# Depthwise filters as sixteen-tile products on TensorE, stores moved behind the shift rows, and a scan whose outputs are begun ahead of it

## The chip, the core and the metric

The kernel runs on one core of a Trainium2 chip, as one launch. The metric is the device time of one execution in microseconds; the time before is the median of two runs.

## What is computed

Four blocks follow each other, each with a residual sum and a layer norm over 128 features, on 2 x 1024 tokens: an attention with 8 heads of 16, a gated feed-forward net with 512 hidden features, a delta-rule attention, and a feed-forward net with weights of +1 and -1. All tensors are float32. The change touches the first and, above all, the third block:

```python
# block 1: scores are q k^T / 4 with 8 heads of 16 for q and k; v has 128 columns a head
p = softmax(einsum('bhsd,bhtd->bhst', q, k) / sqrt(dk));  att = einsum('bhst,bhtd->bhsd', p, v)
out = att.reshape(S, B, D, H).sum(-1).reshape(B, S, D)

# block 3, with q, k, v = silu(causal depthwise convolution of 4 taps), 4 heads of 32
T = inv(eye + tril((k * beta) @ k^T, -1))          # for each chunk of 32 tokens
u, w = T @ (v * beta), T @ (k * beta)
for each chunk i:                                   # 32 chunks, in order
    attn = where(tri, q_i @ k_i^T, 0)
    u_i = u_i - w_i @ S
    o_i = q_i @ S + attn @ u_i
    S = S + k_i^T @ u_i
local_short = causal_dwconv(v, fir_short)           # 3 taps
local_long = causal_dwconv(v, fir_long)             # 31 taps
local_mix = p[..., 0] * v + p[..., 1] * local_short + p[..., 2] * local_long
o = w_global * delta_out + (1 - w_global) * local_mix
o = o * rsqrt(mean(o * o) + eps) * rms_w;  out = o @ Wo
```

## The kernel before

Each block of the net is one block of the program, with a barrier between two. Every engine has a program of its own there, written out in order; semaphores connect them, and no engine overtakes itself. `ps` is PSUM, 8 banks of 128 x 512; tokens stand in 4 groups of 512 (`GROUPS`, two for each batch `b`).

**Block 1, the attention.** For each head, 48 rows of q and k (each split in high and low parts) are stored to DRAM (`q_scratch`, `k_scratch`, `store_rows`, L190) and come back as stacks in `qst` and `kst` (`load_stacks`, L200). A head has two units `u` of four steps. In step `4u + j` TensorE makes scores for row maxima (`row_scores`, L609, L610), VectorE reduces them (`nmx`, L517), GpSimd splits them (`nsplit`), TensorE turns them to rows (L618), ScalarE copies these to `shift_sb` (L327), and SyncE's `load_shift` (L214) writes them by DMA as two more rows of `qst`. With them the scores come out shifted (L630, five steps after the shift was made), ScalarE takes exponentials into one of six buffers `prob` (L333), and two steps later TensorE multiplies them with the values (`pv`, L645) into one bank, which VectorE's `fold` (L524, L528) empties after each head; the next head's first product waits for that. SyncE's order: stores of the first rows, stacks 0 and 1, the other rows of groups 0 and 1, stacks 2 and 3, all rows of groups 2 and 3, and then a loop over heads with shifts, later stacks and the weights of block 2.

**Block 3, the delta rule.** A loop over the groups makes the convolutions as products (L1488 to L1490), the gates, the norms of q and k, and the triangles: for each chunk and head 32 x 32 products of k with k and of k with q (`triangles`, L1547). `low` is the lower triangle, its inverse is made column by column by `invert` (L1065, L1067): batch 0 on GpSimd, batch 1 on VectorE. The results go to DRAM and come back transposed as `tT` (L1055, L1057). Behind the loop TensorE makes 8 of the 31 taps of the long filter as 128 x 128 diagonal products (`FIR_PE`, L1580), ScalarE copies them to `long_` (L1424), and VectorE adds the other 23 taps for both batches (`fir`, L1164), 4 of them ahead of `transitions(0)`, 5 ahead of `transitions(1)` and 37 behind it; GpSimd makes the short filter (L1331 to L1334). For each batch TensorE then makes u and w (L1607), ScalarE copies them (L1428), and TensorE the transitions (L1590, 64 columns) and the input terms (L1590, 32 columns, copied by L1432 to `bc`). Then come the parts of the outputs that need only a chunk's own u (L1637), for both batches. The scan has 32 steps: TensorE writes the input term into a bank with a 128 x 128 identity (L1652), adds eight 32 x 32 products with the state (L1679), ScalarE copies the state (L1436), and the outputs of a chunk follow one chunk later (L1647). In the last eight steps TensorE also turns the filtered values to tokens (L1664); VectorE weighs them (`local`, L1236), GpSimd adds them to `vtok` (L1358, L1360). Then come the blends (`blend_global`, L1241, L1245), the norm and the last product.

## Time and profile before

| | us |
|---|---|
| median of two runs (733.6, 735.64) | 734.62 |
| the profiled execution | 737.62 |
| its span, first to last instruction | 735.9 |
| TensorE busy in the span | 575.4 (78%) |
| VectorE busy | 466.5 (63%) |
| ScalarE busy | 313.8 (43%) |
| GpSimd busy | 196.5 (27%) |

The profile is one execution; times in it count from its first instruction. A busy share is a mean over four blocks of different kinds, so it does not say what a wait is worth: that is read from the stretch where the wait stands and from what was late there. PE is TensorE's products, PEld its weight loads, DVE is VectorE, ACT ScalarE, POOL GpSimd, SPq the order in which SyncE issues DMAs. A float32 product shows as two records. A bracket at the end of a row of the timeline gives the idle time of that engine ahead of the row and who ended it; "issue" there means that the engine waited for nothing that the profile shows.

### The profile page before, as it was taken

The numbers are of one execution on the slowest core, as the hardware profiler recorded it, in microseconds if no ns is written. First come the engines' busy times: TensorE is split into PE (matmuls) and PEld (weight loads), VectorE is DVE, ScalarE is ACT, GpSimd is POOL, SyncE is SP. The second block draws the span as 40 slices with busy tenths as digits, with TensorE's granted clock in tenths as the row PEclk, the third lists the DMA queues.
The fourth block names the chain that finished last, engine by engine and source line by source line (L and its number), as shares of the span: only waits on it lengthen the run. The fifth ranks groups of instructions, "written<-read, shape, count | busy, mean of one in ns | idle before, by whom it ended". The sixth has DMA issues, their size and how long they took to land. (4 is left out here: it accounts for less than half of the span.)

```text
span 735.9 us, 18597 instructions
## 1 busy us (share of the span) xinstructions
PE 575.4 (78%) x7986; PEld 393.6 (53%) x7986; DVE 466.5 (63%) x780; ACT 313.8 (43%) x584; POOL 196.5 (27%) x345
## 2 busy tenths in 40 slices
PE   5829999999999499999894888869634479644994
PEld 2404555555555367777673666634423468533873
DVE  6645999899883343535332233468998799655474
ACT  3205778787788256455552444430101011121441
POOL 6000112445441400000001011798960000515011
PEclk9755999999999699999998899969956755556998
DMA  3991663642400000000000100211203000000001
GB/s 105 232 261 42 140 148 73 126 97 52 89 4 4 0 1 0 1 0 1 1 0 1 30 2 2 61 26 33 59 4 59 6 4 4 3 0 0 1 16 43
DMA packets 37448, 31.79 MB, mean 43 GB/s; under 512 B 22245, under 2 KB 28901, under 8 KB 37366
## 3 DMA queue, kind: packets, MB, share of 16 engines
q1 hardware_dynamic: 36374, 30.08, 17.7%
q8 instruction: 63, 1.03, 0.6%
q10 hardware_dynamic: 992, 0.53, 0.4%
q14 instruction: 19, 0.16, 0.1%
HBM read 20.83 MB, written 9.44 MB: 41 GB/s over the span
## 5 line engine op out<-in xcount | busy, mean ns | idle before, releaser
L517 DVE TENSOR_REDUCE nmx<-ps 128x1 f32<-128x1024 f32 x128 | 155.5, 1219 | 36.1 <-PE ps L610 34.9
L333 ACT ACTIVATE prob<-ps 128x512 f32<-128x512 f32 x256 | 138.5, 595 | 50.6 <-PE ps L630 49.8
L645 PE MATMUL ps<-prob,vp 128*32 128x128 f32 x2048 | 84.4, 284 | 7.5 <-ACT prob L333 7.4
L630 PE MATMUL ps<-qst,kst 50*128 50x512 f32 x256 | 74.2, 512 | 12.2 <-DMA qst<-shift_sb 12.2
L645 PEld LDWEIGHTS ps<-prob,vp 128*32 128x32 f32 x2048 | 49.7, 111 | 55.2 <-issue 29.1
L791 DVE TENSOR_TENSOR h_lo<-hf,h_hi 128x512 fp32r<-128x512 f32 x48 | 33.1, 690 | 59.7 <-ACT h_hi L726 59.3
L842 PE MATMUL ps<-h_hi,w_lo 128*128 128x512 f32 x144 | 58.9, 409 | 4.1 <-DVE h_lo L791 3.7
L1164 DVE SCALAR_TENSOR_TENSOR long_<-vpad,fir_l,long_ 128x1024 f32<-128x1024 f32 x46 | 59.0, 1284 | 1.5
L609 PE MATMUL ps<-kst,qst 48*128 48x512 f32 x128 | 54.5, 429 | 4.7 <-DVE nmx L517 3.1
L844 PE MATMUL ps<-h_hi,w_hi 128*128 128x512 f32 x144 | 57.0, 396 | 0.0
L843 PE MATMUL ps<-h_lo,w_hi 128*128 128x512 f32 x144 | 56.8, 394 | 0.0
L610 PE MATMUL ps<-kst,qst 48*128 48x512 f32 x128 | 54.6, 429 | 0.0
L630 PEld LDWEIGHTS ps<-qst,kst 50*128 50x128 f32 x256 | 31.1, 188 | 38.1 <-issue 19.8
L725 ACT ACTIVATE hf<-ps,ffn_scale 128x512 f32<-128x512 f32 x32 | 22.1, 690 | 45.8 <-PE ps L844 45.8
L752 POOL TENSOR_SCALAR rs<-mv 128x4 f32<-128x4 f32 x8 | 1.8, 227 | 143.8 <-DVE mv L769 143.8
L374 POOL CAST nsplit<-nmx 128x4 fp32r<-128x4 f32 x32 | 6.0, 187 | 126.3 <-DVE nmx L517 123.6
L842 PEld LDWEIGHTS ps<-h_hi,w_lo 128*128 128x128 f32 x144 | 27.0, 188 | 16.7 <-DVE h_lo L791 11.1
L1809 DVE SCALAR_TENSOR_TENSOR h_lo<-ps,h_hi 128x512 fp32r<-128x512 f32 x32 | 21.0, 685 | 18.7 <-ACT h_hi L1760 18.7
L1580 PE MATMUL ps<-vpad,fir_diag 128*128 128x512 f32 x64 | 30.7, 643 | 0.7 <-issue 0.7
L609 PEld LDWEIGHTS ps<-kst,qst 48*128 48x128 f32 x128 | 25.1, 198 | 10.1 <-DVE nmx L517 7.3
L844 PEld LDWEIGHTS ps<-h_hi,w_hi 128*128 128x128 f32 x144 | 27.0, 188 | 6.5
L843 PEld LDWEIGHTS ps<-h_lo,w_hi 128*128 128x128 f32 x144 | 27.1, 188 | 5.7
(251 smaller groups left out, 1177.8 us busy)
## 6 DMA issues: line engine op xcount, KB each, us to landing
qst<-q_scratch SPq DMA_DIRECT2D x31, 192.0 KB, 4.4
kst<-k_scratch SPq DMA_DIRECT2D x31, 192.0 KB, 4.8
w_raw<-L_ffn_h_w SPq DMA_DIRECT2D x8, 256.0 KB, 3.8
X<-L_attn_x SPq DMA_DIRECT2D x4, 256.0 KB, 5.3
q_scratch<-w_hi SPq DMA_DIRECT2D x2, 512.0 KB, 8.9
k_scratch<-w_lo SPq DMA_DIRECT2D x2, 512.0 KB, 9.7
qst<-shift_sb SPq DMA_DIRECT2D x64, 4.0 KB
low_dram<-low SPq DMA_DIRECT2D x8, 128.0 KB, 3.1
```

What stands on the lines that cost most here:

```text
L333: nc.scalar.activation(prob[:, n % PROBS, GT * (t % 2):GT * (t % 2) + GT], ps[:, RINGB + i % RING, :], ACT.Exp, scale=SCORE_SCALE).then_in ...
L517: nc.vector.tensor_reduce(nmx[:, u % 2, j:j + 1], pair, AX.X, ALU.max, negate=True).then_inc(max_done, 1)
L609: nc.tensor.matmul(ps[:, bank, :], qst[0:48, p, P * k:P * k + P], kst[0:48, p, 0:GT], start=True, stop=True)
L610: nc.tensor.matmul(ps[:, bank + 1, :], qst[64:112, p, P * k:P * k + P], kst[64:112, p, GT:S], start=True, stop=True).then_inc(max_psum, 1)
L630: nc.tensor.matmul(ps[:, RINGB + i % RING, :], kst[r:r + 50, p, P * t:P * t + P], half_of(qst[r:r + 50, p, :], u % 2), start=True, stop=Tr ...
L645: last = nc.tensor.matmul(ps[32 * j:32 * j + 32, PVB, P * half:P * half + P], vp[:, h, t, :], prob[:, n % PROBS, c:c + P], start=(t == 0), ...
L791: nc.vector.tensor_tensor(h_lo[:, layer, o, :], hf[:, o, :], h_hi[:, layer, o, :].bitcast(F32), ALU.subtract).then_inc(lo_ready, 1)
L842: nc.tensor.matmul(out, wl, xh, start=start, stop=False)
L843: nc.tensor.matmul(out, wh, xl, start=False, stop=False)
L844: return nc.tensor.matmul(out, wh, xh, start=False, stop=stop)
L1164: ins = nc.vector.scalar_tensor_tensor(long_[:, b], vpad[:, b, t:t + S], fir_l[:, t:t + 1], long_[:, b], ALU.mult, ALU.add)
L1580: last = nc.tensor.matmul(ps[:, g, :], fir_diag[:, t, :], vpad[:, g // 2, off + t:off + t + GT], start=(t == 0), stop=(t == FIR_PE - 1))
```

## The change

Block 1: the stores of groups 2 and 3 and stacks 2 and 3 go into the loop over heads, the first shift stands ahead of them, and the weights of block 2 come one head later. The first product with the values of each head (`u` even, `m` 0) goes one step later.

Block 3: q and k lie side by side in one tensor `kq`, and a triangle's two products are one of 64 columns. Both filters are made by TensorE: for each tap sixteen products of a 32 x 32 diagonal with 512 columns, one for each of 4 heads (row group, and bank) and 4 token groups (column group). ScalarE copies the sums, TensorE turns them to tokens, ScalarE copies them again, VectorE weighs them in place. GpSimd makes the diagonals at the start. For each batch the input terms now come first, then the transitions, and behind these the outputs' own-chunk parts of that batch. In the scan VectorE adds the input term while it reads the state from PSUM; the first step is a copy.

```diff
         def pv_step(u, m):
-            return score_step(u, m) + PV_LAG
+            return score_step(u, m) + PV_LAG + (u % 2 == 0 and m == 0)
...
-            load_stacks(2)
-            load_stacks(3)
-            store_rows(2, all_rows, splits_stored[2])
-            store_rows(3, all_rows, splits_stored[3])
...
             for h in range(NH):
                 load_shift(2 * h)
-                if 1 <= h < 5:
-                    load_ffn_weights(3 * h - 3)
-                if h >= 1 and h + 3 < NH:
+                if h == 0:
+                    load_stacks(2)
+                if h in (1, 2):
+                    store_k(1 + h, all_rows, splits_stored[1 + h])
+                if 2 <= h < 6:
+                    load_ffn_weights(3 * h - 6)
+                if h + 3 < NH:
                     load_stacks(h + 3)
                 load_shift(2 * h + 1)
-                if 1 <= h < 5:
-                    load_ffn_weights(3 * h - 2)
-                    load_ffn_weights(3 * h - 1)
+                if h in (0, 1):
+                    store_q(2 + h, all_rows, splits_stored[2 + h])
+                if 2 <= h < 6:
+                    load_ffn_weights(3 * h - 5)
+                    load_ffn_weights(3 * h - 4)
```

```diff
-                for other, col in ((ks, 0), (qs, 128)):
-                    for n in range(4):
-                        for i in range(16):
...
-                                last = nc.tensor.matmul(ps[32 * c:32 * c + 32, 4 + h, o:o + 32], ks[f, chunk(4 * g + n, c)],
-                                                        other[f, chunk(4 * g + n, c)], start=True, stop=True)
+                for n in range(4):
+                    for i in range(16):
+                        h, c = i % 4, (i + i // 4) % 4
+                        f, t = slice(32 * h, 32 * h + 32), chunk(4 * g + n, c)
+                        last = nc.tensor.matmul(ps[32 * c:32 * c + 32, 4 + h, 64 * n:64 * n + 64], ks[f, t],
+                                                kq[f, :, t], start=True, stop=True)
...
+            def filter_values(k):
+
+                for t in range((FIRL, FIRS)[k]):
+                    for i in range(16):
+                        h, g = i % 4, (i + i // 4) % 4
+                        f = slice(32 * h, 32 * h + 32)
+                        off = GT * (g % 2) + (0, FIRL - FIRS)[k] + t
+                        last = nc.tensor.matmul(ps[32 * g:32 * g + 32, 4 * k + h, :], fir_diag[f, (0, FIRL)[k] + t, :], vpad[f, g // 2, off:off + GT],
+                                                start=(t == 0), stop=(t == (FIRL, FIRS)[k] - 1), skip_group_check=True)
+                last.then_inc(fir_psum, 1)
+
+            def filtered_to_tokens(k):
+                for h in range(4):
+                    pe.wait_ge(fir_copied, 4 * k + h + 1)
+                    for n in range(4):
+                        last = nc.tensor.transpose(ps[:, 4 * k + h, P * n:P * n + P], filtered[:, k, h, P * n:P * n + P], ident[:])
+                    last.then_inc(fir_tok_psum, 1)
...
-            for g in range(GROUPS):
-                off = GT * (g % 2)
-                for t in range(FIR_PE):
-                    last = nc.tensor.matmul(ps[:, g, :], fir_diag[:, t, :], vpad[:, g // 2, off + t:off + t + GT], start=(t == 0), stop=(t == FIR_PE - 1))
-                last.then_inc(fir_psum, 1)
+            pe.wait_ge(gates_biased, GROUPS)
+            filter_values(0)
+            pe.wait_ge(att_ready, GROUPS)
+            filter_values(1)
+            filtered_to_tokens(0)
+            filtered_to_tokens(1)
...
+            pe.wait_ge(fir_tok_ready, 8)
+            for b in range(B):
+
+                pe.wait_ge(inv_in[b], 16)
...
+                last.then_inc(uw_psum, 1)
+
+                pe.wait_ge(uw_ready, b + 1)
+                per_chunk(32, lambda r, n, h: ka[r, 8 * b + n, h, 0, :], lambda r, n, h: uw(b, r, n, h)[:, 0:32],
+                          lambda n, c: (c, 32 * n)).then_inc(b_psum, 1)
+                pe.wait_ge(b_ready, b + 1)
+                per_chunk(64, lambda r, n, h: uw(b, r, n, h)[:, 32:64], lambda r, n, h: ka[r, 8 * b + n, h].rearrange("p a e -> p (a e)"),
+                          lambda n, c: (c, 64 * n)).then_inc(mg_psum, 1)
+                begin_outputs(b)
...
-            input_term(0)
-            for j in range(32):
+            for j in range(1, 32):
...
-                        last = nc.tensor.matmul(ps[f, j % 2, C * b:C * b + C], mt[f, b, c, n, :], state[f, j, b, :], start=False, stop=True,
-                                                skip_group_check=True)
+                        last = nc.tensor.matmul(ps[f, j % 2, C * b:C * b + C], mt[f, b, c, n, :], state[f, j, b, :], start=True, stop=True)
...
-                if j + 1 < 32:
-                    input_term(j + 1)
-                if j >= 24:
-                    filters_to_tokens(j - 24)
```

VectorE (`weigh` multiplies the filtered values by their mixing weights) and GpSimd:

```diff
-            fir(0, FIR_PE, FIR_PE + 4)
+            dve.wait_ge(fir_tok_ready, 8)
+            weigh(0)
+            weigh(1)
             transitions(0)
-            fir(0, FIR_PE + 4, FIR_PE + 9)
+            weigh(2)
+            weigh(3)
             transitions(1)
-            fir(0, FIR_PE + 9, FIRL, done=True)
-            fir(1, FIR_PE, FIRL, done=True)
+            dve.wait_ge(b_ready, B)
+            for j in range(32):
+                added = bc[:, :, j % 4, j // 4, :]
+                if j == 0:
+                    nc.vector.tensor_copy(state[:, 1], added).then_inc(state_ready, 1)
                 else:
+                    dve.wait_ge(state_psum, j)
+                    nc.vector.tensor_tensor(state[:, j + 1], ps[:, j % 2, 0:B * C].rearrange("p (b e) -> p b e", b=B), added,
+                                            ALU.add).then_inc(state_ready, 1)
...
+            nc.gpsimd.tensor_tensor(fir_diag[:, 0:FIRL, :], eye.broadcast_to([P, FIRL, C]),
+                                    fir_l[:].rearrange("p (t o) -> p t o", o=1).broadcast_to([P, FIRL, C]), ALU.mult)
...
-            for b in range(B):
-                pool.wait_ge(silu_done, 6 * b + 6)
-                for t in range(FIRS):
...
-                    link(nc.gpsimd.tensor_tensor(tapped, src, tap, ALU.mult))
-                    ins = nc.gpsimd.tensor_tensor(short[:, b], short[:, b], tapped, ALU.add)
```

How SyncE's order of DMAs stands before, in block 1, where the first shifts (`qst<-shift_sb`) are sent (`w_hi` and `w_lo` hold the split q and k of groups 2 and 3):

```order
L211 DMA qst<-q_scratch 48x1024
L212 DMA kst<-k_scratch 48x1024
L194 DMA q_scratch<-w_hi 128x2x512
L195 DMA q_scratch<-w_hi 128x512
L197 DMA k_scratch<-w_lo 128x2x512
L198 DMA k_scratch<-w_lo 128x512
L194 DMA q_scratch<-w_hi 128x2x512
L195 DMA q_scratch<-w_hi 128x512
L197 DMA k_scratch<-w_lo 128x2x512
L198 DMA k_scratch<-w_lo 128x512
L217 DMA qst<-shift_sb 2x4x128 x6
```

And SyncE's order at the same place now, from the last store of group 1 to the first store of group 2:

```order
L200 DMA k_scratch<-ksp 96x512
L223 DMA qst<-shift_sb 2x4x128 x2
L217 DMA qst<-q_scratch 48x1024
L218 DMA kst<-k_scratch 48x1024
L217 DMA qst<-q_scratch 48x1024
L218 DMA kst<-k_scratch 48x1024
L217 DMA qst<-q_scratch 48x1024
L218 DMA kst<-k_scratch 48x1024
L217 DMA qst<-q_scratch 48x1024
L218 DMA kst<-k_scratch 48x1024
L223 DMA qst<-shift_sb 2x4x128 x2
L193 DMA q_scratch<-w_hi 128x2x512
```

The first shift has moved from behind stacks 2 and 3 and eight stores to ahead of them all, the second from behind the stores to ahead of them.

TensorE's order before, in block 3, from the last turning of k (`ident,ks`) to the first steps of the scan (`mt` is the transitions, `prep` holds the input terms):

```order
L1527 MATMUL ps<-ident,ks 128x128 x4
L1580 MATMUL ps<-vpad,fir_diag 128x512 x32
L1607 MATMUL ps<-vk,tT 32x64 x128
L1590 MATMUL ps<-ka,inv_flat 32x64 x128
L1590 MATMUL ps<-inv_flat,ka 32x32 x128
L1607 MATMUL ps<-vk,tT 32x64 x128
L1590 MATMUL ps<-ka,inv_flat 32x64 x128
L1590 MATMUL ps<-inv_flat,ka 32x32 x128
L1637 MATMUL ps<-inv_flat,ka 32x32 x256
L1652 MATMUL ps<-prep,ident 128x64
L1679 MATMUL ps<-state,mt 32x32 x8
L1652 MATMUL ps<-prep,ident 128x64
```

TensorE's order at the same place now:

```order
L1512 MATMUL ps<-ident,kq 128x128 x4
L1563 MATMUL ps<-vpad,fir_diag 32x512 x544
L1571 MATMUL ps<-ident,filtered 128x128 x32
L1619 MATMUL ps<-vk,tT 32x64 x128
L1591 MATMUL ps<-inv_flat,ka 32x32 x128
L1591 MATMUL ps<-ka,inv_flat 32x64 x128
L1603 MATMUL ps<-inv_flat,ka 32x32 x128
L1619 MATMUL ps<-vk,tT 32x64 x128
L1591 MATMUL ps<-inv_flat,ka 32x32 x128
L1591 MATMUL ps<-ka,inv_flat 32x64 x128
L1603 MATMUL ps<-inv_flat,ka 32x32 x128
L1651 MATMUL ps<-state,mt 32x32 x32
```

The 32 products of the filter have become 544 and the 32 turnings come here, each batch's own-chunk parts (L1603) stand behind its transitions, and the input products of the scan are gone.

## Rows read from the trace of the kernel before

**Rows 1.** Stretches: length; busy PE, PEld, DVE, ACT, POOL; clock; DMA share, GB/s.

```profile
44.00:56.40 12.40, 0.22 (x1) 0.00 (x0) 1.33 (x2) 0.26 (x1) 0.00 (x0) 0.50 0.99 307
...
596.00:622.00 26.00, 26.00 (x772) 21.51 (x775) 25.28 (x21) 5.11 (x24) 0.00 (x0) 0.50 0.02 4
```

**Rows 2.** Timeline of TensorE, first shifted scores: start, length, line, operation, idle before.

```profile
56.44 0.80 PE L630 MATMUL ps<-qst,kst 50*128 50x512 f32 x2 [12.22 <-DMA qst<-shift_sb]
```

**Rows 3.** Timeline of SyncE's issues: first load of stack 2, first shifts.

```profile
38.44 0.30 SPq L211 DMA_DIRECT2D qst<-q_scratch  x1
...
46.35 18.79 SPq L217 DMA_DIRECT2D qst<-shift_sb  x6
```

**Rows 4.** Timeline of ScalarE: the first shift rows.

```profile
38.74 0.26 ACT L327 CAST shift_sb<-ps 8x128 fp32r<-8x128 f32 x1 [4.26 <-PE ps L618]
```

**Rows 5.** Waits: engine, line, waited for, us in total, times, longest.

```profile
PE ps L645 <- ACT prob L333: 7.4, 15, 0.5
```

**Rows 6.** Timeline of TensorE: products with the values, 16 records and 32.

```profile
237.79 0.64 PE L645 MATMUL ps<-prob,vp 128*32 128x128 f32 x16
...
238.80 1.08 PE L645 MATMUL ps<-prob,vp 128*32 128x128 f32 x32
```

**Rows 7.** Timeline of ScalarE: copies behind the second and third filter group.

```profile
507.70 0.59 ACT L1424 COPY long_<-ps 128x512 f32<-128x512 f32 x1 [6.29 <-PE ps L1580]
514.57 0.59 ACT L1424 COPY long_<-ps 128x512 f32<-128x512 f32 x1 [6.28 <-PE ps L1580]
```

**Rows 8.** Timeline of TensorE: the triangles of one group, start and end.

```profile
449.75 1.25 PE L1547 MATMUL ps<-ks 32*32 32x32 f32 x126
...
454.38 0.29 PE L1547 MATMUL ps<-qs,ks 32*32 32x32 f32 x16 [2.40 <-issue]
```

**Rows 9.** Timeline of TensorE from the filter to the scan.

```profile
490.74 30.66 PE L1580 MATMUL ps<-vpad,fir_diag 128*128 128x512 f32 x64 [0.72 <-issue]
524.36 4.63 PE L1607 MATMUL ps<-vk,tT 32*32 32x64 f32 x213 [2.96 <-DMA tT<-inv_dram]
...
560.71 5.76 PE L1607 MATMUL ps<-vk,tT 32*32 32x64 f32 x256 [15.63 <-DMA tT<-inv_dram]
...
587.48 1.27 PE L1637 MATMUL ps<-inv_flat,ka 32*32 32x32 f32 x128 [1.86 <-issue]
591.21 1.93 PE L1637 MATMUL ps<-inv_flat,ka 32*32 32x32 f32 x128 [2.46 <-issue]
...
595.59 0.69 PE L1652 MATMUL ps<-prep,ident 128*128 128x64 f32 x2
596.21 0.44 PE L1679 MATMUL ps<-state,mt 32*32 32x32 f32 x16
```

**Rows 10.** Timeline of GpSimd: first and last operation of its inverse.

```profile
473.61 0.25 POOL L1065 TENSOR_TENSOR inv_flat<-inv_flat 128x31 f32<-128x31 f32 x1 [3.65 <-DMA inv_flat<-low_dram]
...
515.75 0.44 POOL L1067 TENSOR_TENSOR inv_flat<-inv_flat 128x31 f32<-128x31 f32 x1
```

**Rows 11.** Timeline of VectorE: its inverse, the long filter's end, the first blend.

```profile
500.93 0.20 DVE L1065 TENSOR_TENSOR inv_flat<-inv_flat 128x31 f32<-128x31 f32 x1 [2.13 <-DMA inv_flat<-low_dram]
...
520.82 2.40 DVE L1067 TENSOR_TENSOR inv_flat<-inv_flat 128x252 f32<-128x252 f32 x1
...
539.12 0.42 DVE L1067 TENSOR_TENSOR inv_flat<-inv_flat 128x252 f32<-128x252 f32 x1
...
552.79 0.21 DVE L1067 TENSOR_TENSOR inv_flat<-inv_flat 128x31 f32<-128x31 f32 x1
...
576.57 48.70 DVE L1164 SCALAR_TENSOR_TENSOR long_<-vpad,fir_l,long_ 128x1024 f32<-128x1024 f32 x37
...
637.84 0.69 DVE L1241 TENSOR_TENSOR low<-ps,gates 128x512 f32<-128x512 f32 x1 [0.21 <-PE ps L1647]
```

**Rows 12.** Timeline of ScalarE: the state copies of the first two steps.

```profile
596.71 0.21 ACT L1436 COPY state<-ps 128x64 f32<-128x64 f32 x1 [14.72 <-PE ps L1679]
597.70 0.21 ACT L1436 COPY state<-ps 128x64 f32<-128x64 f32 x1 [0.77 <-PE ps L1679]
```

More of the change, by code:

```diff
@@ L963, in program @@
     mt = sb4("mt", [P, B, 4, 8, C])
[L964 removed]
+    kq = sb4("kq", [P, 2, B * S])
+    ks, qs = kq[:, 0, :], kq[:, 1, :]
     vpad = sb4("vpad", [P, B, S + FIRL - 1])
@@ L1086, in times_beta @@
                                                 gates[:, t, 0:4].rearrange("p (h o) -> p h o", o=1).broadcast_to([P, 4, C]), ALU.mult)
-                last.then_inc(done, 1)
+                last.then_inc(done[g // 2], 1)
         def triangles_times_beta(engine, eng, g):
@@ L1276, in last_norm @@
                 last.then_inc(x3_ready, 1)
-            dve.wait_ge(signs_in, 16 * 6)
-            nc.vector.tensor_tensor(sw0[:], k0[:, 0, :], k0[:, 1, :], ALU.subtract)
-            dve.wait_ge(short_done, B)
-            for g in FINAL:
-                local(g, 0)
-                local(g, 1)
             blend_global(0)
@@ L1420, in _ @@
             ktok_copy(GROUPS - 1)
-            for g in range(GROUPS):
-                act.wait_ge(fir_psum, g + 1)
-                nc.scalar.copy(long_[:, g // 2, GT * (g % 2):GT * (g % 2) + GT], ps[:, g, :]).then_inc(fir_begun, 1)
+            for k in range(2):
+                act.wait_ge(fir_psum, k + 1)
+                for h in range(4):
+                    nc.scalar.copy(filtered[:, k, h, :], ps[:, 4 * k + h, :]).then_inc(fir_copied, 1)
+            for k in range(2):
+                for h in range(4):
+                    act.wait_ge(fir_tok_psum, 4 * k + h + 1)
+                    nc.scalar.copy(filtered[:, k, h, :], ps[:, 4 * k + h, :]).then_inc(fir_tok_ready, 1)
             for b in range(B):
@@ L1427, in _ @@
                 for k in range(4):
-                    last = nc.scalar.copy(inv_flat[:, b].rearrange("p i e -> p (i e)")[:, 512 * k:512 * k + 512], ps[:, 4 + k, :])
+                    last = nc.scalar.copy(inv_flat[:, b].rearrange("p i e -> p (i e)")[:, 512 * k:512 * k + 512], ps[:, k, :])
                 last.then_inc(uw_ready, 1)
@@ L1628, in o_region, with begin_outputs @@
                 return ps[32 * c:32 * c + 32, 4 + h, C * t:C * t + C]
-            for b in range(B):
+            def begin_outputs(b):
                 for n in range(8):
```

178 lines of the change are left out of this document (61 added, 117 removed).

## The prediction

> **What bounds the kernel now.** I read the stretches first, then the timeline of TensorE around its long idle times, then the other engines there. The reader is to see five things. First, in the stretch from 44.0 to 56.4 us no engine computes (TensorE 0.22 us) while the DMA engines are 99% busy at 307 GB/s [rows 1]; TensorE's next product waits 12.22 us for the first shift rows [rows 2]. ScalarE had those rows ready at 39.0 [rows 4], but SyncE, which issues in order, sends them from 46.35 on, behind the bulk that it began at 38.44 [rows 3]. Second, fifteen waits of 0.5 us at the product with the values, 7.4 us in all [rows 5], one for each head after the first. Third, each group of triangles: 126 of its 256 records pass in 1.25 us, then the engine gets no instructions for 2.40 us, so the group takes 449.75 to 454.67, 4.9 us [rows 8]. Fourth, TensorE waits 15.63 us at 560.71 for the second batch's inverse [rows 9], which VectorE finishes at 553.0 because its operations run four to six times longer while GpSimd does the short filter: 2.40 us against 0.42 us for the same 252 columns [rows 11]. Fifth, the scan runs from 595.59 to 637.8 at half clock [rows 1, 9, 11], and VectorE's filter, 48.7 us of it from 576.57 on, still ends inside it [rows 11].
>
> **Shift rows.** The change puts the first shift ahead of stacks 2 and 3 and spreads the stores of groups 2 and 3 behind shifts 1 to 4. SyncE is free once the stacks' stores have landed, at 38.44 [rows 3], and the shift is ready at 39.0 [rows 4], so it goes out at once into an idle queue, well before TensorE reaches the scores at 44.2 (56.44 less 12.22 [rows 2]). I take the whole 12.2 us. What replaces it as a risk are shifts 2 to 5, each behind a store of 0.79 MB: at 307 GB/s [rows 1] that is 2.6 us, and a shift is made five steps before it is needed. Bounds: 2 us gained (four stores late by 2.6 us each) to 12.2.
>
> **The fold.** The first product with the values of each head goes one step later, so that VectorE's fold of the head before is over. At most the 7.4 us of rows 5 go. But two products now fall into one step and none into the step before, and ScalarE's exponentials, which fill a ring of three banks, come next in line. I take 4 us; bounds 0 to 7.4.
>
> **Triangles.** The products with k and with q become one of 64 columns: 128 records a group instead of 256. Half as many records passed in 1.25 us before the supply ran dry [rows 8]; I take 1.5 us for the group, so 3.4 us less each. Two groups lie ahead of the first inverse and four ahead of the filters. GpSimd's inverse (473.61 to 516.2 [rows 10]) ends 6.8 us earlier, at 509.4, and TensorE's product with it starts at 517.6 instead of 524.36 [rows 9], the stores and loads between them unchanged. Bounds: 4 to 10 us for the two groups (the products behind them may also keep their clock).
>
> **Filters on TensorE.** VectorE loses 46 passes, GpSimd ten; TensorE gets 34 taps of 16 products, 32 x 32 weights against 512 columns, each two records: 68 rounds of 16 records. A record of 512 columns costs 6.87 us / 16 = 0.429 us at full clock (one group of eight products ended at 507.70, the next at 514.57 [rows 7]). If all sixteen tiles run together, that is 68 x 0.429 = 29.2 us. No row has sixteen tiles on long columns. The nearest row with different moving data in the four column tiles is the product with the values: sixteen records more took 1.08 - 0.64 = 0.44 us [rows 6], 27.5 ns each, while one alone of 128 columns would take 0.429 / 4 = 107 ns: 3.9 tiles at once. I see nothing in the rows that would hold four row tiles apart, so I take sixteen, and keep as bounds 29.2 us (sixteen) and 116.7 us (four). Instructions come at 3.73 us for 128 records (587.48 to 591.21 [rows 9]), which over 32 records a tap would be 0.93 us against 0.86 us; what is fetched ahead covers the difference. The filters start at 490.74 [rows 9] less 4 x 3.4, 477.1, and end at 506.3; sixteen copies of 0.59 us [rows 7], half of them beside the products, and 32 transposes add 6.5 us: 512.8. That is 4.8 us ahead of 517.6, so they cost nothing: the cover is GpSimd's inverse. Each microsecond beyond 34 us is one microsecond of the whole.
>
> The Trainium skill speaks against this ("TensorE: Matmul & The Clock Gate", section "Measured speedup vs the span model"): sixteen tiles packed 4 x 4 gave 10.6, not 16. By that the filters would take an estimated 44 us. Rows 6 show the same kind of loss in a single pass but not when a second one follows, and here 68 follow each other; so I count on the second, and put the first among the rivals.
>
> **From the inverse to the scan.** This stretch is 71.2 us (524.36 to 595.59 [rows 9]). The 15.6 us of waiting go, if the second inverse is there in time: it starts 13.6 us earlier (500.93 to 487.3), the ten operations of about 2.2 us that ran beside the short filter (the one of 2.40 us is one of them) shrink to about 0.5 us, 17 us less, so of 52 us (500.93 to 553.0 [rows 11]) some 35 are left, to 522.5, and with the 7.7 us of store and load (553.0 to 560.71 [rows 9, 11]) it is in at 530, long before TensorE has done with the first batch, at about 546. What is added: the own-chunk products read the copies only after one more wait of half of 4 x 0.59 us for each batch, one old wait goes, +1.5; and 256 records that came fetched ahead in 5.76 us after the long wait will take the supply's 7.5 us, +1.7. 71.2 - 15.6 + 3.2 = 58.8, so the scan starts at 517.6 + 58.8 = 576.4: 19.2 us gained, triangles included. Bounds 12 to 23.
>
> **Scan.** Now 42.2 us to the first blend at 637.84 [rows 11]. A step is 0.99 us (596.71 to 597.70 [rows 12]): 0.50 from its first product at 596.21 [rows 9] to the copy, 0.21 of copy, and the rest the 128 x 64 input product that TensorE does in between. That product and the late transposes (eight of the 32 steps) go; VectorE adds the input while it reads. Its add of 64 columns isn't shown; nearest is ScalarE's copy, 0.21, and its way back to TensorE I take as 0.15 to 0.2: 0.88 us. The supply allows 32 records in 0.93 us [rows 9], and I take that: 31 x 0.93 = 28.8, with the first copy and the last 64 records 30.5 us. 11.7 us gained; bounds 8 (1.04 a step) to 14 (0.85). The final blends, which wait for nothing from GpSimd any more, I put at zero: GpSimd adds those local parts before the scan begins.
>
> **Edits at nothing.** The weights of the FFN load one head later, and the last of them still lands in head 5, before GpSimd splits the first in unit 13 (head 6). GpSimd makes the diagonal weights at the start of the stage, where it would wait for ScalarE's first copy of v. VectorE's eight weighings stand between its inverse and the scan, where it waits for TensorE; without that cover each costs about what a 128 x 512 blend does, under 1 us.
>
> **Sum.** 12.2 + 4 + 19.2 + 11.7 = 47.1 us. The profiled execution took 737.6 (735.9 of span and 1.7 around it): 690.5. It lies 3.0 above the median of the runs shown, 734.6, so the forecast there is 688.
>
> **Rivals.** A: the rounds do not run into each other. Each round then costs as the single pass of rows 6 does, 0.64 / 0.44 of it: 29.2 becomes 42.5, the filters end at 526 instead of 512.8, 8.5 us late: 696. For it stands that 16 tiles change weights at each record; against it the second pass in rows 6. The Trainium skill's 10.6 ("Measured speedup vs the span model") would give an estimated 698. B: the filters run at half clock, as the 32 x 32 tiles of the scan do (0.50 [rows 1]): 58.4 us, end 542, 24.4 late: 712. Against it: the filter that stands there now got its full clock after its first group [rows 7], and the columns are as long. C, the one that ends slower: the four tiles of a row group share one moving stream, so that only four products run at once. 116.7 us, end 600.3, 82.7 late: 771. It decides from 5.8 tiles at once downwards (29.2 + 4.8 + 47.1 = 81 us of filters). Against it stands 3.9 for four column tiles with different data; nothing here shows them together with four row tiles for long. D: the bulk spread behind the shifts only moves the wait: four stores of 2.6 us, 10 of the 12.2 us lost: 698. Against it: five steps of lead. The change would then not do what its first part says.
>
> **How the numbers follow.** Forecast 0.55, A 0.15, B 0.09, C 0.08, D 0.10, something else 0.03. The likeliest case has its own range of 677 to 696 (fold and scan at their better bounds and the clock kept behind the triangles; or the scan at 1.04 and no gain at the fold). A and D end at 696 to 698 and B at 712, so 675 to 712 leaves out C and a little more. A difference of 2%, 14.7 us, is about what a measurement of this kernel can tell from none: 720 and below. All but C and part of B and the rest are there: 0.88 faster, 0.04 within, 0.08 slower.
>
> **What would show it.** Right: TensorE's first scores near 44 us with no idle time before them; no wait of 0.5 us at the first product with the values; triangles of about 1.5 us; filters as one block of 1088 records in 29 to 34 us; the first product with the inverse waiting for its DMA and not for the filters; no long wait before the second; scan steps of 0.9 us. Wrong: the filter block over 34 us, or shift rows named again as what TensorE waits for; and the forecast as a whole fails if the filter block is over 80 us.

## The result, and the profile after

The changed kernel takes 694.2 us in the median of eleven runs (685.7 to 704.4) beside 737.0 for the kernel before in ten (733.6 to 749.9). The ratio is 0.936, with 0.932 to 0.940 as its interval; of 737.0 us that is 47.2 us less, 689.8 us. The same file once more, beside other runs of the kernel before, gave 0.944 (0.938 to 0.950). The ratio leaves out executions in which TensorE's clock was lower than in the others, five of these eleven (by the medians over all, 694.2 to 737.0, it would be 0.942); the profiled one (697.3 us, span 695.2) is of that kind too, so its block 1 is read below with other profiles beside it.

The stages of both profiled executions, cut at the same instructions (us). The marks are the start of the first shifted scores, the end of the last product with the values, the start of block 3's first turning of `X`, the first product with the inverse, the first product of the scan (before: its first input term) and the first blend.

| stage | before | forecast | after |
|---|---|---|---|
| start to first shifted scores | 56.4 | 44.2 | 42.9 |
| from there to the last product with the values | 184.2 | 180.2 | 191.8 |
| to block 3 | 162.9 | 162.9 | 162.9 |
| to the first product with the inverse | 120.8 | 114.0 | 112.0 |
| to the scan | 71.2 | 58.8 | 58.2 |
| scan, to the first blend | 42.2 | 30.5 | 28.4 |
| from there to the end | 98.1 | 98.1 | 99.0 |

Block 3 gave 35.6 us where 30.9 were forecast (6.8 + 12.4 + 11.7). Block 1 gave 6 us in this execution where 16.2 were forecast.

TensorE's timeline of the changed kernel: the first shifted scores (row 1 answers to [rows 2]), the two places where later ones waited, one group of triangles ([rows 8]), and the way from the filters to the scan ([rows 9]).

```profile
42.85 0.79 PE L637 MATMUL ps<-qst,kst 50*128 50x512 f32 x2
...
50.80 0.80 PE L637 MATMUL ps<-qst,kst 50*128 50x512 f32 x2 [0.97 <-DMA qst<-shift_sb]
...
77.55 0.65 PE L637 MATMUL ps<-qst,kst 50*128 50x512 f32 x2 [1.90 <-DMA qst<-shift_sb]
...
423.77 1.48 PE L1529 MATMUL ps<-kq 32*32 32x64 f32 x128
...
466.24 37.08 PE L1563 MATMUL ps<-vpad,fir_diag 32*32 32x512 f32 x1088 [0.72 <-issue]
503.26 3.71 PE L1571 MATMUL ps<-ident,filtered 128*128 128x128 f32 x32
509.53 2.76 PE L1619 MATMUL ps<-vk,tT 32*32 32x64 f32 x181 [2.56 <-ACT filtered L1412]
...
516.90 1.96 PE L1591 MATMUL ps<-inv_flat,ka 32*32 32x32 f32 x181 [2.15 <-ACT inv_flat L1416]
```

The wait of 12 us is gone, and so is the one of 15.6 us before the second batch. New are a wait of 1.90 us for a shift at 77.55 and the filters' block of 37.08 us. The view puts the wait of the first product with the inverse down to ScalarE's copies of the filtered values; the runs below show that the load of the inverse came in still later.

The waits of TensorE in block 1, beside [rows 5]: engine, line, waited for, us in total, times, longest.

```profile
PE ps L637 <- DMA qst<-shift_sb: 3.5, 4, 1.9
...
PE ps L637 <- ACT prob L340: 2.9, 13, 0.2
```

The fifteen waits of 0.5 us (7.4 in all) have become thirteen of 0.22 (2.9 in all), at the shifted scores: the exponentials are next in line, as the fold's paragraph feared, but for less than half the price.

Why the shift at 77.55 came late is in the issues of SyncE and in ScalarE's timeline. ScalarE first (the row on which the second shift of head 2 is made), then SyncE.

```profile
69.92 0.26 ACT L334 CAST shift_sb<-ps 8x128 fp32r<-8x128 f32 x1
```

```profile
67.16 1.87 SPq L241 DMA_DIRECT2D ffn_scale<-L_ffn_w_s  x2
69.07 0.91 SPq L241 DMA_DIRECT2D ffn_scale<-L_ffn_h_s  x2
70.02 0.43 SPq L242 DMA_DIRECT2D w3s<-L_ffn_w_s  x1
70.50 0.43 SPq L217 DMA_DIRECT2D qst<-q_scratch  x1
70.97 0.42 SPq L218 DMA_DIRECT2D kst<-k_scratch  x1
71.44 0.42 SPq L217 DMA_DIRECT2D qst<-q_scratch  x1
71.90 0.42 SPq L218 DMA_DIRECT2D kst<-k_scratch  x1
72.37 1.27 SPq L223 DMA_DIRECT2D qst<-shift_sb  x2
```

The rows were ready at 70.2 and sent at 72.37, 2.2 us late: SyncE was issuing five small loads of scales and the four loads of a stack, 0.4 us and more each. The stack, 0.79 MB, was ahead of the shift in the queue as well, and the rows landed at 77.5, 5.1 us after they were sent.

What it cost is in the clock. Stretches of the changed kernel (columns as in [rows 1]), and the starts of VectorE's folds, one for each head:

```profile
72.00:76.00 4.00, 3.43 (x59) 2.00 (x57) 3.95 (x6) 3.22 (x7) 1.25 (x4) 1.00 1.03 194
76.00:80.00 4.00, 2.45 (x22) 1.38 (x24) 1.33 (x2) 1.09 (x2) 0.04 (x1) 0.72 0.79 199
80.00:84.00 4.00, 4.00 (x42) 1.87 (x40) 2.23 (x2) 2.17 (x4) 0.34 (x2) 0.50 0.00 0
84.00:100.00 16.00, 16.00 (x144) 8.44 (x146) 9.22 (x10) 8.01 (x16) 1.63 (x6) 0.50 0.43 101
100.00:104.00 4.00, 4.00 (x45) 2.12 (x45) 2.58 (x3) 2.55 (x6) 0.00 (x0) 0.79 0.16 46
```

```profile
73.20 0.44 DVE L531 STREAM_TRANSPOSE folded<-ps 128x256 f32<-128x256 f32 x1
...
90.92 0.44 DVE L531 STREAM_TRANSPOSE folded<-ps 128x256 f32<-128x256 f32 x1
...
106.67 0.44 DVE L531 STREAM_TRANSPOSE folded<-ps 128x256 f32<-128x256 f32 x1
...
117.63 0.44 DVE L531 STREAM_TRANSPOSE folded<-ps 128x256 f32<-128x256 f32 x1
```

Behind the wait the granted clock is 0.50 (1.2 GHz) until about 102 us, though TensorE is busy throughout. Heads take 17.7 and 15.8 us instead of the 10.96 of the next: 11.6 us are lost, of which the wait itself is 1.9.

Last the scan. VectorE's timeline ([rows 11, 12]): two state additions, the last one and the first blend.

```profile
569.07 0.23 DVE L1240 TENSOR_TENSOR state<-ps,prep 128x64 f32<-128x64 f32 x1 [0.56 <-PE ps L1651]
569.86 0.23 DVE L1240 TENSOR_TENSOR state<-ps,prep 128x64 f32<-128x64 f32 x1 [0.56 <-PE ps L1651]
...
594.29 0.23 DVE L1240 TENSOR_TENSOR state<-ps,prep 128x64 f32<-128x64 f32 x1 [0.56 <-PE ps L1651]
596.21 0.69 DVE L1246 TENSOR_TENSOR low<-ps,gates 128x512 f32<-128x512 f32 x1 [1.69 <-PE ps L1638]
```

A step takes 0.79 us alone and 0.87 on the average ((594.29 - 569.07) / 29), since at every fourth step, on the whole, the 32 records of step and outputs come late: the steps from 573 us on take 0.78 three times and then 1.11 or 1.38, so that four of them, 128 records, take 3.46 to 3.74 us.

### The profile page after: what moved, and what is told of

Read it like the earlier page. It is cut to its first block and busy times, and to the rows that moved or that the text cites. A ratio compares the mean times of both kernels' runs of the same rounds, so it can differ in the third digit from the quotient of the medians.

```text
span 695.2 us, 19385 instructions
## 1 busy us (share of the span) xinstructions
PE 564.3 (81%) x8418; PEld 391.1 (56%) x8418; DVE 398.6 (57%) x766; ACT 311.7 (45%) x564; POOL 173.6 (25%) x329
## 5 line engine op out<-in xcount | busy, mean ns | idle before, releaser
L340 ACT ACTIVATE prob<-ps 128x512 f32<-128x512 f32 x256 | 136.8, 597 | 35.1 <-PE ps L637 34.6
L637 PE MATMUL ps<-qst,kst 50*128 50x512 f32 x256 | 80.2, 530 | 6.5 <-DMA qst<-shift_sb 3.5
L652 PEld LDWEIGHTS ps<-prob,vp 128*32 128x32 f32 x2048 | 52.9, 115 | 44.0 <-issue 19.9
L616 PE MATMUL ps<-kst,qst 48*128 48x512 f32 x128 | 58.8, 460 | 4.6 <-DVE nmx L524 4.0
L617 PE MATMUL ps<-kst,qst 48*128 48x512 f32 x128 | 57.2, 448 | 0.0
L637 PEld LDWEIGHTS ps<-qst,kst 50*128 50x128 f32 x256 | 32.5, 197 | 38.1 <-ACT prob L340 23.6
L1563 PE MATMUL ps<-vpad,fir_diag 32*32 32x512 f32 x1088 | 37.1, 624 | 0.7 <-issue 0.7
L1563 PEld LDWEIGHTS ps<-vpad,fir_diag 32*32 32x32 f32 x1088 | 26.8, 105 | 10.5 <-issue 3.4
L616 PEld LDWEIGHTS ps<-kst,qst 48*128 48x128 f32 x128 | 26.5, 207 | 9.2 <-DVE nmx L524 7.5
```

The costliest lines, as they stand in the source:

```text
L340: nc.scalar.activation(prob[:, n % PROBS, GT * (t % 2):GT * (t % 2) + GT], ps[:, RINGB + i % RING, :], ACT.Exp, scale=SCORE_SCALE).then_in ...
L616: nc.tensor.matmul(ps[:, bank, :], qst[0:48, p, P * k:P * k + P], kst[0:48, p, 0:GT], start=True, stop=True)
L617: nc.tensor.matmul(ps[:, bank + 1, :], qst[64:112, p, P * k:P * k + P], kst[64:112, p, GT:S], start=True, stop=True).then_inc(max_psum, 1)
L637: nc.tensor.matmul(ps[:, RINGB + i % RING, :], kst[r:r + 50, p, P * t:P * t + P], half_of(qst[r:r + 50, p, :], u % 2), start=True, stop=Tr ...
L652: last = nc.tensor.matmul(ps[32 * j:32 * j + 32, PVB, P * half:P * half + P], vp[:, h, t, :], prob[:, n % PROBS, c:c + P], start=(t == 0), ...
L1563: last = nc.tensor.matmul(ps[32 * g:32 * g + 32, 4 * k + h, :], fir_diag[f, (0, FIRL)[k] + t, :], vpad[f, g // 2, off:off + GT], start=(t ...
```

## The experiments

Each ratio is to the kernel before, timed on the same chip.

**The changed kernel again** (no edit).

> The changed kernel once more, nothing edited, for rows from an undisturbed profile. Expected: 0.936 of the kernel before, about 690 us; first shifted scores near 43 us without idle time; the block of the filters (1088 records) between 29.2 us (sixteen tiles at full clock throughout) and 37 us (full clock only after the first 4 us); one step of the scan 0.85 to 0.93 us.

Ratio 0.944 (0.938 to 0.950), median 694.2. First shifted scores at 42.67, the filters' block 37.2 us, the first steps 0.78 us. Its block 1 shows the same wait (1.94 us at 77.7) and a clock of 0.50 soon behind it, here until 114 us.

**Block 1, one part at a time**, both on the kernel before. `before_shift` takes in SyncE's new order alone, `before_fold` this line alone:

```diff
-            return score_step(u, m) + PV_LAG
+            return score_step(u, m) + PV_LAG + (u % 2 == 0 and m == 0)
```

> The kernel before with SyncE's new order of block 1 alone (first shift ahead of stacks 2 and 3, stores of groups 2 and 3 behind shifts, weights of block 2 one head later). My sum: 12.2 us less than before (0.983). Rival D (the bulk only moves the wait, four stores of 2.6 us each late): 2 us less (0.997). Second theory: the products behind the former idle time also get their full clock 13 us earlier, so the gain is more than the idle time itself: 12.2 plus up to 4 us (0.978).

> The kernel before with the first product with the values of each head one step later, nothing else. My sum: 4 us less (0.9946), 15 heads with 0.44 us a head measured beside the other edits would be 6.6 us (0.991). Rival: the exponentials come next in line and nothing is gained (1.000).

SyncE's order alone: 0.9885 (0.9846 to 0.9924), that is 8.5 us less (5.6 to 11.4), between my sum and rival D. The first scores start at 43.14, 13.3 us earlier; at 78.34 TensorE waits 1.77 us for the same shift of head 2, and that head takes 13.00 us where the others take 11.38. The clock stays at 1.00 here. In the profiles the last product with the values ends 10.6 us earlier than before (230.03 against 240.67): the 13.3 less 1.6 for that head and 1.0 for a shift at 51.31. The fold alone: 0.9962 (0.9917 to 1.0008), 2.8 us less (-0.6 to 6.1). In its profile VectorE's folds stand 11.02 us apart in the mean where they stood 11.38 apart, 0.36 us a head and 5.4 us for fifteen; by the time the 4 us cannot be told from the 5.4, nor clearly from nothing. Together the two parts give 11.3 us, not 16.2.

**Triangles as two products again** in the changed kernel:

```diff
-                for n in range(4):
-                    for i in range(16):
...
+                for a in range(2):
+                    for n in range(4):
+                        for i in range(16):
...
-                        last = nc.tensor.matmul(ps[32 * c:32 * c + 32, 4 + h, 64 * n:64 * n + 64], ks[f, t],
-                                                kq[f, :, t], start=True, stop=True)
+                            o = 64 * n + 32 * a
+                            last = nc.tensor.matmul(ps[32 * c:32 * c + 32, 4 + h, o:o + 32], ks[f, t],
+                                                    kq[f, a, t], start=True, stop=True)
```

> The changed kernel with each triangle product of 64 columns taken apart into two of 32 (first all with k, then all with q), 256 records more in each of four groups. If the filters set when the first product with the inverse can start, all four groups count; if GpSimd's inverse does, two. My sum's price, 3.4 us a group: 6.8 us (two groups) to 13.6 us (four). The rival price, 5 us a group, because the 2.4 us without instructions also cost TensorE its full clock behind them: 10 to 20 us. So 697 to 704 against 700 to 710, beside 690 for the changed kernel.

Ratio 0.9645 (0.9549 to 0.9741), 711 us: some 15 to 21 us more than the changed kernel. From the start of block 3 to the first product with the inverse it is 131.7 us, not 112.0, and all four groups count, as the filters are what comes last here (the load of `tT` was sent at 509.18, the product starts at 524.62). The four groups, with the products behind them, cost 5.0, 5.3, 6.5 and 3.0 us more, 4.9 on the average. TensorE's timeline of the third shows where they come from:

```profile
457.71 1.72 PE L1531 MATMUL ps<-kq 32*32 32x32 f32 x180
462.24 1.05 PE L1531 MATMUL ps<-kq 32*32 32x32 f32 x76 [2.81 <-issue]
463.22 0.80 PE L1473 MATMUL ps<-x_hi,wc_lo 128*128 128x512 f32 x1
463.81 0.63 PE L1474 MATMUL ps<-x_lo,wc_hi 128*128 128x512 f32 x1
```

Behind the gap the granted clock is 0.50 until about 469 us, and the convolution's twelve products follow each other every 0.43 us; in the changed kernel (first one at 425.18, the last at 427.84) every 0.23, at a clock of 1.00. Of the 6.5 us the gap is 2.8, the twelve products are 2.4, and the triangles themselves the rest.

**What sets the pace of the filters.** `fir_half_cols` gives each product 256 columns, `fir_16_taps` leaves out taps 17 to 31.

```diff
-                        last = nc.tensor.matmul(ps[32 * g:32 * g + 32, 4 * k + h, :], fir_diag[f, (0, FIRL)[k] + t, :], vpad[f, g // 2, off:off + GT],
+                        last = nc.tensor.matmul(ps[32 * g:32 * g + 32, 4 * k + h, 0:256], fir_diag[f, (0, FIRL)[k] + t, :], vpad[f, g // 2, off:off + 256],
```

```diff
-                for t in range((FIRL, FIRS)[k]):
+                for t in range((16, FIRS)[k]):
...
```

> The changed kernel with 256 columns instead of 512 in every product of the filters (the second half of the tokens of each group is left out of both filters); the count of instructions is the same. If columns set the pace, the block of 1088 records falls from 37.1 us to about 19 us. If the supply of instructions sets it (3.73 us for 128 records, 0.93 us a tap), it stays at 32 to 37 us. If it is the clock at the start alone, 0.43 us a round behind it with 512 columns: half of that here, 15 us plus 2.

> The changed kernel with 16 of the 31 long taps (taps 17 to 31 are left out of the long filter), so the filters end some 14 us earlier. If the filters set the first product with the inverse, and GpSimd's inverse is far from being late, 10 to 14 us less (680 us against 693 for the changed kernel); if the inverse comes in just behind, as my sum's two terms (512.8 and 517.6) and the landing of its load near 509 in the changed kernel's profile say, 0 to 2 us less, and the wait of the first product names the DMA of tT.

With half the columns (one execution, 688.2 us) the block still takes 32.7 us (457.08 to 489.75), in a beat that is not the columns':

```profile
473.25 2.76 PE L1563 MATMUL ps<-vpad,fir_diag 32*32 32x256 f32 x128 [0.70 <-issue]
476.98 2.76 PE L1563 MATMUL ps<-vpad,fir_diag 32*32 32x256 f32 x128 [0.97 <-issue]
480.71 2.76 PE L1563 MATMUL ps<-vpad,fir_diag 32*32 32x256 f32 x128 [0.97 <-issue]
```

128 records every 3.73 us, as in [rows 9]: 0.466 us for sixteen, whatever their columns. With 16 taps the block takes 21.46 us; fifteen taps are 15.6 us, 1.04 us a tap or 0.52 a round. The time hardly moves: 0.9365 (0.9278 to 0.9453), and the first product with the inverse comes 111.1 us after the start of block 3, against 112.0 and 113.7 in the two profiles of the changed kernel. SyncE and TensorE there:

```profile
492.07 0.37 SPq L1065 DMA_DIRECT2D tT<-inv_dram  x1
```

```profile
497.25 3.05 PE L1619 MATMUL ps<-vk,tT 32*32 32x64 f32 x105 [17.03 <-issue]
```

TensorE stood idle for 17 us. The view names no releaser, but the load of `tT` was sent at 492.07 and takes 5.1 us to land by the view of the DMAs: the product starts 5.18 us behind the issue. SyncE and ScalarE in the changed kernel:

```profile
504.36 0.37 SPq L1065 DMA_DIRECT2D tT<-inv_dram  x1
```

```profile
505.27 4.06 ACT L1412 COPY filtered<-ps 128x512 f32<-128x512 f32 x8
```

Its product at 509.53 starts 5.17 us behind the issue of the load, and 0.20 us behind ScalarE's last copy (509.33); in its second profile 5.18 and 0.72 us (515.27; load sent at 510.09, copies over at 514.55). Where the copies are last, as with the split triangles, the product starts 0.06 us behind them (524.56, 524.62). So in the changed kernel the inverse still came in last, with the filters over 0.2 and 0.7 us ahead of it, and the second theory held. The 0.9 and 2.6 us between these profiles are on the inverse's own way: its store took 2.6 us here until the load was sent, and 3.5 and 4.2 us in the changed kernel, where GpSimd was also 1.0 us later in the second profile. Why the store took longer the runs don't show.

**Is the way from the inverse to the scan bound by the supply of instructions?** The products of u and w taken apart:

```diff
-                            last = nc.tensor.matmul(ps[r, n // 2, (4 * (n % 2) + h) * 64:(4 * (n % 2) + h) * 64 + 64],
-                                                    tT[r, b, 8 * h + n, :], vk[r, 8 * b + n, h].rearrange("p a e -> p (a e)"),
+                            for a in range(2):
+                                o = (4 * (n % 2) + h) * 64 + 32 * a
+                                last = nc.tensor.matmul(ps[r, n // 2, o:o + 32], tT[r, b, 8 * h + n, :], vk[r, 8 * b + n, h, a, :],
...
```

> The changed kernel with each product of u and w (64 columns) taken apart into two of 32: 256 more records for each batch, the same columns. If the supply of instructions (3.73 us for 128 records) sets the stretch from the first product with the inverse to the scan, it grows from 58.2 us by 2 x 7.5 = 15 us. If the waits for copies, the 4 us of each batch in which TensorE waits for ScalarE, set it, the new records are fetched beside them and it grows by 7 us or less; if columns do, by nothing.

The stretch grows from 58.2 to 73.3 us, by 15.1, which is the supply's price to a few tenths (512 records at 3.73 us for 128 are 14.9; 719.7 us as a whole in one execution, with a long stretch of half clock in block 1 besides). Before and after, the stretch has the same 2048 records, 59.7 us at 3.73 for 128; the change took its one long wait out, and little more was to be had there without fewer records.

**The scan's step as it was** in the changed kernel: the input term goes back to TensorE's identity product, and ScalarE copies the state.

```diff
-                    nc.vector.tensor_tensor(state[:, j + 1], ps[:, j % 2, 0:B * C].rearrange("p (b e) -> p b e", b=B), added,
-                                            ALU.add).then_inc(state_ready, 1)
...
+                nc.scalar.copy(state[:, j + 1], ps[:, j % 2, 0:B * C].rearrange("p (b e) -> p b e", b=B)).then_inc(state_ready, 1)
```

> The changed kernel with the scan's step as it was (input term by an identity product of 128 x 64 on TensorE, state copied by ScalarE; 32 steps), the late turnings of the filtered values not put back. My sum: 0.99 us a step against 0.93, with the first step and the turnings 11.7 us, of which this undoes 0.06 x 31 + 1 = 3 us. By the steps of 0.87 us that the changed kernel's profile shows: 0.12 x 31 + 1 = 4.7 us, so 697 to 698 beside 693. Rival: the gain of the scan came from the turnings alone, and this kernel's steps stay under 0.9 us.

Ratio 0.951 (0.941 to 0.961); the scan takes 35.7 us from its first input term (558.41) to the first blend (594.14), 7.3 more than in the changed kernel. Its first steps are 0.99 us (the products of two of them start at 560.02 and 561.01), but once outputs stand between them they get longer, and ScalarE's copies (559.54 to 592.69) make it 1.07 on the average. Both sizes that I gave were too small and the rival falls: of 13.8 us that the scan gained, 7.3 are the step's own. The rest, 6.5 by subtraction, goes with the turnings that moved. ScalarE's last copies of the state in the kernel before show them:

```profile
622.26 0.21 ACT L1436 COPY state<-ps 128x64 f32<-128x64 f32 x1 [0.83 <-PE ps L1679]
...
635.88 0.21 ACT L1436 COPY state<-ps 128x64 f32<-128x64 f32 x1 [1.68 <-PE ps L1679]
```

These are the last seven steps, 1.95 us each, beside 1.06 on the average of the 24 steps before them: 6.2 us.

**Bulk behind both shifts** (`shift_ahead`), in the changed kernel:

```diff
-                if 2 <= h < 6:
-                    load_ffn_weights(3 * h - 6)
-                if h + 3 < NH:
+                if h + 3 < NH and h < 2:
                     load_stacks(h + 3)
                 load_shift(2 * h + 1)
+                if h + 3 < NH and h >= 2:
+                    load_stacks(h + 3)
+                if 2 <= h < 6:
+                    load_ffn_weights(3 * h - 6)
```

> The changed kernel with SyncE's bulk moved once more: from head 2 on, stacks and weights stand behind the second shift of a head, not between the two. In the changed kernel's profiles the second shift of head 2 is ready at 69.9 us, is sent at 72.4 behind five small loads and four stacks, and TensorE waits 1.9 us for it; behind that wait its clock is at 0.50 for 25 to 40 us in two profiles of three. Theory: without the wait the clock stays at 1.00, block 1 is shorter by 2 to 12 us (187 to 180 us from the first shifted scores to the last product with the values), and the times lie closer together. Rival: the drop of the clock has another cause and comes all the same; then 2 us or nothing is gained, and it shows in the same stretch.

Ratio 0.928 (0.913 to 0.942), median 686.7; the interval overlaps the changed kernel's, so the time alone doesn't settle it. The profile does: the shift of head 2 is sent at 69.08 and nobody waits for it; the folds are 10.94 us apart, and the clock is 1.00 where it was 0.50.

```profile
72.08 0.44 DVE L533 STREAM_TRANSPOSE folded<-ps 128x256 f32<-128x256 f32 x1
...
83.02 0.44 DVE L533 STREAM_TRANSPOSE folded<-ps 128x256 f32<-128x256 f32 x1
...
93.97 0.44 DVE L533 STREAM_TRANSPOSE folded<-ps 128x256 f32<-128x256 f32 x1
```

```profile
76.00:80.00 4.00, 4.00 (x64) 2.12 (x61) 3.94 (x4) 3.52 (x8) 0.39 (x2) 1.00 0.52 129
80.00:84.00 4.00, 3.78 (x48) 1.98 (x47) 3.50 (x6) 3.29 (x7) 0.60 (x3) 1.00 0.28 80
84.00:100.00 16.00, 15.78 (x258) 8.90 (x255) 14.90 (x15) 13.03 (x27) 2.66 (x10) 1.00 0.77 180
```

All seven profiles with the changed block 1 (the changed kernel twice and the five kernels above that keep it) show the wait, 1.5 to 2.1 us, and a lower clock behind it; the head there takes 14.2 to 17.7 us. The three with the bulk behind both shifts (this one and the two below) show neither. The wait alone does not bring the fall, as the 1.77 us in `before_shift` show.

**A version faster than both.** `shift_and_early` adds two things to `shift_ahead`: GpSimd weighs its triangles first, and the first product with the inverse waits for four copies. `all_early` moves the turnings behind that product instead. From the edit of `all_early`, without SyncE's part and ScalarE's copies:

```diff
-                times_beta(nc.gpsimd, pool, g)
                 triangles_times_beta(nc.gpsimd, pool, g)
+                times_beta(nc.gpsimd, pool, g)
...
             filter_values(1)
-            filtered_to_tokens(0)
-            filtered_to_tokens(1)
...
-            pe.wait_ge(fir_tok_ready, 8)
+            pe.wait_ge(fir_copied, 4)
...
                 last.then_inc(uw_psum, 1)
+                if b == 0:
+                    filtered_to_tokens(0)
...
+                if b == 0:
+                    filtered_to_tokens(1)
                 pe.wait_ge(b_ready, b + 1)
...
+                pe.wait_ge(fir_tok_ready, 8)
                 begin_outputs(b)
```

> As the last, but the turnings stay ahead of the inverse's products, which wait for the first four of their copies alone. The filters then still end last (first product 110 us after the start of block 3 at best, against 112), whatever GpSimd gains: 2 us less than with SyncE's order alone, so 0.92 to 0.928 of the kernel before.

> A version meant to be faster than both: SyncE's bulk as in shift_ahead; GpSimd weighs the triangles of its two groups before the values and keys, so that its inverse starts 4 to 5 us earlier; and the turnings of the filtered values stand inside the first batch's u and w and input terms, so that the first product with the inverse waits for neither the turnings nor their copies. Expected beside the changed kernel: 2 to 12 us from block 1 (no 1.9 us wait, no half clock behind it), and 4 to 5 us at the first product with the inverse (107 to 108 us after the start of block 3, not 112), of which up to 2 us go to the 64 records of the turnings that now stand in the stretch that the supply of instructions limits. So 676 to 685 us, ratio 0.91 to 0.925. Rival: the inverse's early start is lost at VectorE's or SyncE's end, and only block 1 is gained.

`all_early`: 0.921 (0.917 to 0.925), 680.3 us, and its six runs lie between 676.7 and 683.2. `shift_and_early`: 0.925 (0.920 to 0.931), 681.0 us. Both are below the changed kernel's 0.936 (0.932 to 0.940); the two cannot be told apart by the time. From the start of block 3 to the first product with the inverse they take 105.7 and 110.5 us (112.0 after the change): GpSimd's inverse starts 53.5 and 53.9 us into block 3, not 59.5. In `shift_and_early` the turned filters now come last; in `all_early`, where the load of the inverse was sent at 489.42, it and the filters come about together, and nothing stands between the filters and the product:

```profile
493.42 1.40 PE L1570 MATMUL ps<-vpad,fir_diag 32*32 32x512 f32 x18
494.75 1.42 PE L1627 MATMUL ps<-vk,tT 32*32 32x64 f32 x85
```

To the scan `all_early` needs 59.3 us, 1.1 more, for the turnings, which show as 32 records: 5.2 us are left of 6.3.

## Why the sum was right, and which terms were not

**The shift rows and the fold** (-12.2 and -4): the first scores came forward by 13 us, as the first step said, but "I take the whole 12.2 us" failed, and shift rows were named again as what TensorE waits for, which I had set as a sign of being wrong. I had looked for the danger behind the stores of 0.79 MB. It came at head 2, from SyncE and its queue: nine small and middle loads in a row held SyncE for 5.2 us, with a shift ready among them for the last 2.2, and the rows then took 5.1 us to land, behind a stack as large as one of those stores. `shift_ahead` takes both away at once, so how much each has of it stays open. That is rival D's mechanism at one place, with 1.6 us as the price of the wait at full clock and a lower clock behind it that none of my terms had. The fold is worth 0.36 to 0.44 us a head, 5.4 to 6.6 us where the clock is kept. In the profiles with split triangles, 16 taps and the old scan the last product with the values ended 10.4, 17.5 and 14.4 us earlier than before; 16.2 was forecast.

**The triangles** (3.4 us a group): mis-sized. The products themselves take 1.48 us, as forecast, but one group is worth 4.9 on the average, since the gap also took the clock from the twelve products behind it; this was the upper end of my bounds. GpSimd's inverse starts 59.5 us into block 3 where it started at 70.0, 10.6 us sooner and not 6.8.

**The filters** (0.429 us a round, 29.2 in all, with cover): the step "what is fetched ahead covers the difference" failed. A round takes 0.52 us, and the first 4 us run at half clock, behind 4.15 us in which TensorE waited for VectorE's `kq` ahead of the last triangles (462.75):

```profile
468.00:470.00 2.00, 2.00 (x50) 1.01 (x35) 2.00 (x7) 0.00 (x0) 1.78 (x3) 0.50 0.54 81
470.00:472.00 2.00, 2.00 (x81) 1.35 (x65) 1.97 (x6) 0.00 (x0) 1.84 (x3) 0.93 0.96 144
```

68 x 0.52 = 35.4 of the 37.1; the 1.7 that are left I put down to the clock. Sixteen tiles do run nearly together, 0.429 x 16 / 0.52 = 13.2 at once, so rivals B and C fall, and A's 42.5 us was too much; but the block passed the 34 us that I had set as a mark. The Trainium skill's 10.6 ("TensorE: Matmul & The Clock Gate", section "Measured speedup vs the span model") would be an estimated 0.65 us a round, which the trace does not bear out here. That the filters cost next to nothing all the same is luck: they began 4.8 us sooner than I had reckoned and took 7.9 longer, their last copies came 2.6 us later than forecast (111.8 us into block 3, not 109.2), and the product with the inverse 2.0 sooner (112.0, not 114.0). Of the 4.8 us of cover 0.2 were left, 0.7 in the second profile.

Where 0.52 comes from is open. Columns alone would be 0.429, the supply alone 0.466, and neither run tells what the remaining 0.05 us are.

**From the inverse to the scan** (58.8; 58.2 measured): the long wait went for the reason given. VectorE's inverse takes 38.5 us where it took 52.1 and 35 was forecast, its operations on 252 columns 0.42 to 0.69 us where three took 2.10 to 2.54; its load was sent at 518.12 and takes 5.3 us to land, and TensorE came to it at 537. The rest of the sum was right in size and only in part in kind: it added 1.5 us for waits for ScalarE's copies and 1.7 for the supply, while by `uw_split` the supply sets the whole stretch: 59.7 us for its 2048 records at the mean rate. **The scan** (30.5; 28.4 measured): steps of 0.87 instead of 0.93, because the step's own pace is 0.79 and the records hold it up only about every fourth time. The gain was also made of other parts than I had said: the old step, 0.99 by the two rows that I read, was 1.06 on the average, and nearly half of the gain is the turnings'.

In sum block 3 gave 4.7 us more than its terms (2.2 in the second profile). Block 1, by the ratio and with these 35.6, gave 47.2 - 35.6 = 11.6 of 16.2, about what its two parts gave alone, 11.3; in the profiled execution it gave 10 less than forecast. That 47.1 and the ratio's 47.2 agree so closely is luck: a miss of 4.7 one way and one of 4.6 the other.

## What to carry to other kernels

Count instructions before columns: where a stretch of small products needs more than the supply gives, merging two products is worth what the records cost; here that was 15.1 us for 512 records, and a gap in the supply cost the clock of the products behind it as well. SyncE issued in order and took 0.4 us and more for each DMA here; put what the next step waits for ahead of every batch of loads, small ones too. Where a wait has two possible ends, do not take the view's name for it: set the time of the load's issue, and the time that it takes to land, beside the end of the other. And price a wait of TensorE by what its clock does behind it, read from the granted clock, not by the wait alone.

## What the runs showed of the hardware that was not expected

- The supply: 128 records in 3.73 us, the same for products of 32, 64 and 256 columns (single stretches of 128 took 3.45 to 4.3); 512 more records cost 15.1 us.
- The clock: with the same instructions in block 1 it rose to 1.00 as early as 49 us (16 taps) and as late as 69 (triangles split, u and w split), with work dense from 43 on, and behind one wait of 1.5 to 2.1 us it was at 0.50 for 3 to some 35 us. Behind a wait of 1.77 us it fell with the split triangles and did not fall in `before_shift`. What decides it the runs don't show.
